# One loop of an expert layer: input load and choice of place ahead by a step, weight loads with a wait each

## The chip, the cores and the metric

The kernel runs on one core of one Trainium2 chip. The metric is the time of one execution in device microseconds (us). Everything is 32-bit floating point. The engines are named as in the profile: PE is the matrix engine (PEld is its weight load, PEq or PEldq its sequencer), DVE the vector engine, ACT the scalar engine, POOL the GpSimd engine, SP the engine that here only issues DMAs. A "q" behind an engine's name marks its sequencer, which waits, computes addresses and issues DMAs, in program order with the engine's own work.

## The reference, cut to what matters

The input is 4 sequences of 1024 tokens with 256 features. A state-space layer (projection, a short convolution, a scan in chunks, output projection) is followed by a layer of experts; both sit between layer norms and residual additions. The change touches only the routed experts:

```python
x = hidden_states.reshape(-1, 256)                     # 4096 tokens
probs = softmax(x @ gate_w.T)                          # 64 experts
topk_w, topk_idx = top_k(probs, 6); topk_w /= sum(topk_w)
combine = sum(one_hot(topk_idx, 64) * topk_w[..., None], axis=1)
h = silu(einsum('th,eih->tei', x, experts_w1))         # 256 -> 176 for each expert
y = einsum('tei,ehi->teh', h, experts_w2)              # 176 -> 256
routed_out = einsum('teh,te->th', y, combine)
```

A token needs only its 6 experts, so the kernel computes 24,576 pairs of a token and an expert, sorted by expert.

## The kernel before, in words

The kernel is one launch with stages one after the other: `prepare` and `scan` (the state-space layer), `route` (router and shared expert, and each token's row scattered to its experts' pages in `x_rows`), `tables` (a list of tiles), `experts` (`p5_` tiles in the source, `p_` in the profile), and `combine` (the six results of a token added). `experts` is the stage of the change.

**Tiles.** The pairs of one expert are cut into tiles of 128 rows; an expert has a few tiles, and a tile n belongs to one expert. A row of `x_rows` has 256 features and, behind them, 18 numbers: the token's six experts, the six places of their results, and the six weights. The loop of each engine takes four tiles a round (`WIDE = 4`), its body written out for q = 0 to 3 with n = 4·round + q. `rounds` comes from a table, so each engine's loop has a branch back once in four tiles. What a step of one engine waits for, it waits for in program order: everything behind the wait on that engine stands too.

**One step of each engine**, at tile n:

- PE (lines 1547 to 1604): `turn(n+3)` waits for the input load of tile n+3 and transposes it (line 1549); `up(n+2)` reads the tile's expert number from a table into registers (line 1500), waits for that expert's weights and for `xT`, and multiplies by w1 (line 1561); `turn_hidden(n+1)` transposes the hidden values (line 1571); `down(n)` multiplies by w2 (line 1579).
- DVE: `keep_xT(n+3)` (line 1608) moves the transposed input out of PSUM; `silu(n+2)` (line 1632); `targets(n)` (lines 1622 and 1626) makes the rows to scatter to, after the scatter of tile n-4 has landed; `pick(n+3)` (lines 1614 and 1616) chooses, of a row's six places and weights, the one of this expert. `pick(n+3)` waits until the results of tile n-1 are kept, since both use buffer (n+3) mod 4.
- ACT: `tanh(n+2)` (line 1661); `keep_hT(n+1)` (line 1666); the result of tile n times its weight, called `y_kept` (line 1684); then, after `pick` and `turn` of tile n+2 (their input buffer is free then), `load_x(n+6)`: it reads a page number (line 1655) and issues the DMA of 137 KB (line 1656).
- POOL: `scatter(n)` (line 1529) waits for `targets` and `y_kept`, and scatters the tile's 128 rows to `y_rows` by an indirect DMA.
- SP: `load(e)` loads w1 (line 1512) and w2 (line 1514) of expert e into buffer e mod 4. It waits (line 1510) until the last tile of expert e-4 has passed `down` (semaphore `y`, count `freed`), and until the loads of expert e-1 have landed (line 1511).

`done(n, back)` is the semaphore value that says that tile n-back has been done. In all these steps, PE's banks for the transposed input, the hidden values, the transposed hidden values and the result are two each.

Of the kernel before, what the change touches and what calls it, by code (L numbers as in the profile page):

```python
# [39 lines left out]
LEAD = 4  # L40
# [3 lines left out]
def done(n, back=0):  # L44

    return n + 1 + LEAD - back


def wait_alone(eng, sem, value, passed):

    eng.wait_ge(sem, value)
    eng.sem_inc(passed, 1)
# [1402 lines left out]
def experts(nc, once, c, tok, dram, x_rows, y_rows):  # L1460
# [8 lines left out]
    WIDE = 4  # L1469
# [5 lines left out]
    with loop_semaphores(nc, names) as s, ExitStack() as ctx:  # L1475
        def sb(name, shape, dt=F32):
            return ctx.enter_context(nc.sbuf_tensor(name, shape, dt))
# [14 lines left out]
        weight = sb("p5_weight", [128, WIDE, 1])  # L1492
# [10 lines left out]
        def rounds(eng):  # L1503
            return eng.value_load(tok["rounds"][0:1, 0:1], min_val=1, max_val=MAXT // WIDE)

        @block.sync
        def _(sp):
            def load(e):
                freed = sp.value_load(tok["freed"][0:1, bass.ds(e, 1)], min_val=0, max_val=MAXT)
                sp.wait_ge(s["y"], freed + LEAD)  # L1510
                sp.wait_ge(s["w_loaded"], 32 * e + LEAD)
                sp.dma_start(w1[:, bass.ds(e % WB, 1), :].rearrange("p a b -> p (a b)"),
                             dram["w1"][bass.ds(e, 1)].rearrange("a p b -> (a p) b")).then_inc(s["w_loaded"], 16)
                sp.dma_start(w2[:, bass.ds(e % WB, 1), :].rearrange("p a b -> p (a b)"),
                             dram["w2"][bass.ds(e, 1)].rearrange("a p b -> (a p) b")).then_inc(s["w_loaded"], 16)

            with sp.Fori(0, WB) as e:
                load(e)

            with sp.Fori(WB, NE) as e:  # L1520
                load(e)
            sp.wait_ge(s["w_loaded"], 32 * NE + LEAD)
# [76 lines left out]
        @block.vector  # L1599
        def _(dve):  # L1600
            for q in range(WIDE):
                last = nc.vector.tensor_scalar(to[:, q], c["blank"][:, q:q + 1], -1.0, None, ALU.add)
            last.then_inc(blank_targets, 1)

            def keep_xT(n, q):
                dve.wait_ge(s["turned"], done(n))
                dve.wait_ge(s["h"], done(n, 2))
                nc.vector.tensor_copy(xT[:, q % 2], ps_x[q % 2][:, 0:KH * TILE]).then_inc(s["xT"], 1)  # L1608

            def pick(n, q):  # L1610

                expert = tok["expert"][:, bass.ds(n, 1)]
                dve.wait_ge(s["y_kept"], done(n, WIDE))
                nc.vector.scalar_tensor_tensor(picked[:, q, 0], xe[:, q, H:H + TOPK], expert, xe[:, q, H + TOPK:H + 2 * TOPK],
                                               ALU.is_equal, ALU.mult, accum_out=target_f[:, q]).then_inc(s["target"], 1)
                nc.vector.scalar_tensor_tensor(picked[:, q, 1], xe[:, q, H:H + TOPK], expert, xe[:, q, H + 2 * TOPK:ROW],
                                               ALU.is_equal, ALU.mult, accum_out=weight[:, q]).then_inc(s["weight"], 1)

            def targets(n, q, round_of_q):

                dve.wait_ge(s["target"], done(n))
                nc.vector.scalar_tensor_tensor(blank[:, q], target_f[:, q], 0.0, c["blank"][:, q:q + 1], ALU.is_equal, ALU.mult)\
                    .then_inc(s["target_kept"], 1)
                dve.wait_ge(s["target_kept"], done(n))
                dve.wait_ge(y_scattered[q], 16 * round_of_q + 16)
                nc.vector.scalar_tensor_tensor(to[:, q], blank[:, q], -1.0, target_f[:, q], ALU.add, ALU.add)\
                    .then_inc(s["targets"], 1)

            def silu(n, q):
                dve.wait_ge(s["tanh"], done(n))  # L1630
                dve.wait_ge(s["h_turned"], done(n, 2))
                nc.vector.scalar_tensor_tensor(hh[:, q % 2], th[:, q % 2], 1.0, ps_h[q % 2][:, 0:EI], ALU.add, ALU.mult)\  # L1632
                    .then_inc(s["silu"], 1)

            keep_xT(0, 0)
            pick(0, 0)
            keep_xT(1, 1)
            pick(1, 1)
            silu(0, 0)
            keep_xT(2, 2)  # L1640
            pick(2, 2)
            silu(1, 1)
            with dve.Fori(0, rounds(dve)) as it:
                for q in range(WIDE):
                    n = WIDE * it + q
                    keep_xT(n + 3, (q + 3) % WIDE)
                    silu(n + 2, (q + 2) % WIDE)
                    targets(n, q, it)
                    pick(n + 3, (q + 3) % WIDE)

        @block.scalar
        def _(act):
            def load_x(n, q):

                page = act.value_load(tok["page"][0:1, bass.ds(n, 1)], min_val=0, max_val=PAGES * PAGE // 128 - 1)
                act.dma_start(xe[:, q], pages[bass.ds(page, 1)].rearrange("a p r -> (a p) r")).then_inc(s[f"x_loaded{q}"], 16)

            def tanh(n, q):
                act.wait_ge(s["h"], done(n))
                act.wait_ge(s["silu"], done(n, 2))  # L1660
                nc.scalar.activation(th[:, q % 2], ps_h[q % 2][:, 0:EI], ACT.Tanh, scale=0.5).then_inc(s["tanh"], 1)  # L1661

            def keep_hT(n, q):
                act.wait_ge(s["h_turned"], done(n))
                act.wait_ge(s["y"], done(n, 2))
                nc.scalar.activation(hT[:, q % 2], ps_t[q % 2][0:EK, 0:2 * TILE], ACT.Copy).then_inc(s["hT"], 1)  # L1666

            for n in range(WIDE):
                load_x(n, n)
            tanh(0, 0)  # L1670
            for n in range(2):
                act.wait_ge(s["weight"], done(n))
                act.wait_ge(s["turned"], done(n))
                load_x(n + WIDE, n)
            tanh(1, 1)
            keep_hT(0, 0)
            with act.Fori(0, rounds(act)) as it:
                for q in range(WIDE):
                    n = WIDE * it + q
                    tanh(n + 2, (q + 2) % WIDE)  # L1680
                    keep_hT(n + 1, (q + 1) % WIDE)
                    act.wait_ge(s["y"], done(n))
                    act.wait_ge(y_scattered[q], 16 * it + 16)
                    nc.scalar.activation(ys[:, q], ps_y[q % 2][:, 0:H], ACT.Identity, scale=weight[:, q]).then_inc(s["y_kept"], 1)  # L1684
                    act.wait_ge(s["weight"], done(n + 2))
                    act.wait_ge(s["turned"], done(n + 2))
                    load_x(n + 2 + WIDE, (q + 2) % WIDE)
            n_rounds = rounds(act)
            for q in range(WIDE):
                wait_alone(act, s[f"x_loaded{q}"], 16 * n_rounds + 16 + (16 if q < 2 else 0) + LEAD, s["act_passed"])  # L1690
# [226 lines left out]
```

## Time and profile before

| | us |
|---|---|
| median of 3 runs (lowest, highest) | 1799.32 (1797.64, 1809.03) |
| the profiled execution's own time | 1804.54 |
| its span, first to last instruction | 1802.7 |
| the experts' loop, from the first to the last product with w2 | 1140.3 to 1679.6 |

The profile shows one execution. The span is what the views divide; the execution's own time is 1.8 us longer. The expert stage is 30% of the span, and it is the only one in which an instruction of the change runs. What comes ahead of it ends before about 1128 us, and what comes after it (`combine`, from about 1687 us) starts when the last scatter has landed. In the timeline, consecutive equal instructions are merged into one row with their number (x4), and the number in brackets is the idle time of the engine just before, with the event that ended it. The ends of matmuls are modelled, so intervals are better read from start to start.

### The profile page before, as it was taken

How to read it: one execution, taken by the hardware profiler on the slowest of the kernel's cores; microseconds unless marked ns; L12 is line 12 of the kernel's file. 1: busy time of each engine (PE TensorE's matmuls, PEld its weight loads, DVE VectorE, ACT ScalarE, POOL GpSimd, SP SyncE). 2: the span in 40 equal slices, each digit the busy share in tenths (PEclk: the TensorE clock that was granted, in tenths of full speed). 3: DMA queues.
4: the chain of work that ended last, by engine and by line, in shares of the span. 5: the costliest groups of instructions: out<-in, count | busy, mean ns of one | idle time of the engine just before them, and what ended most of it. 6: DMA issues, size and time to landing. Idle time of an engine off the chain costs nothing. (4 is left out here: it accounts for less than half of the span.)

```text
span 1802.7 us, 42551 instructions
## 1 busy us (share of the span) xinstructions
PE 1468.6 (81%) x11754; PEld 1128.5 (63%) x11755; DVE 1178.7 (65%) x4493; ACT 789.1 (44%) x2166; POOL 655.5 (36%) x680
## 2 busy tenths in 40 slices
PE   4759999999999999955867740788888988889797
PEld 3547777777677777733444520677777777777686
DVE  3348998989989889847788852455555555555222
ACT  3536666665666565522323110344444444444111
POOL 5221322223222233202677775344333444443100
PEclk9969999999999899866978875899999999999899
DMA  4122222332223322201232332545445555554585
GB/s 131 46 94 95 93 93 93 118 114 93 93 93 122 110 93 93 94 25 56 87 127 100 109 110 84 166 152 160 154 149 161 155 165 157 159 155 136 205 295 201
DMA packets 103877, 222.55 MB, mean 123 GB/s; under 512 B 18706, under 2 KB 62356, under 8 KB 103828
## 3 DMA queue, kind: packets, MB, share of 16 engines
q1 hardware_dynamic: 47056, 127.15, 21.9%
q0 software_dynamic: 20352, 57.37, 8.4%
q10 hardware_dynamic: 36420, 37.44, 7.7%
q8 instruction: 23, 0.38, 0.1%
q14 instruction: 26, 0.21, 0.0%
HBM read 97.51 MB, written 124.39 MB: 123 GB/s over the span
## 5 line engine op out<-in xcount | busy, mean ns | idle before, releaser
L1529 POOL DMA_INDIRECT y_rows<-p_y,p_to x228 | 218.6, 959 | 329.6 <-ACT p_y L1684 293.6
L1579 PE MATMUL p_y<-p_w,p_hT 88*128 x912 | 235.5, 380 | 0.0
L1561 PE MATMUL p_h<-p_w,p_xT 128*128 x920 | 192.2, 332 | 50.1 <-DVE p_xT L1608 25.8
L1324 POOL DMA_INDIRECT x_rows<-row,scatter_to x192 | 189.4, 986 | 100.0 <-issue 56.5
L1661 ACT ACTIVATE p_th<-p_h 128x176 f32<-128x176 f32 x230 | 72.9, 317 | 331.8 <-PE p_h L1561 318.9
L1632 DVE SCALAR_TENSOR_TENSOR p_h<-p_th,p_h 128x176 f32<-128x176 f32 x230 | 77.7, 338 | 201.5 <-ACT p_th L1661 200.9
L704 POOL TENSOR_TENSOR small<-small,c_minus_half 128x1 f32<-128x1 f32 x32 | 17.6, 550 | 498.5 <-DVE small L823 498.5
L1561 PEld LDWEIGHTS p_h<-p_w,p_xT 128*128 128x128 f32 x920 | 138.6, 191 | 82.6 <-issue 79.1
L640 ACT ACTIVATE xbd<-xdt 32x128 f32<-32x128 f32 x512 | 157.1, 307 | 68.1 <-DVE xdt L770 62.5
L1579 PEld LDWEIGHTS p_y<-p_w,p_hT 88*128 88x128 f32 x912 | 155.4, 190 | 12.5
L724 DVE SCALAR_TENSOR_TENSOR acc<-xw,c_conv_w,acc 128x128 f32<-128x128 f32 x480 | 146.8, 356 | 22.5 <-ACT acc L609 17.9
L698 POOL TENSOR_TENSOR v<-r_dAp,c_until 128x512 f32<-128x512 f32 x128 | 149.1, 1194 | 0.0
L1549 PE MATMUL p_turn<-c_ident,p_xe 128*128 128x128 f32 x462 | 92.3, 281 | 52.1 <-DMA p_xe<-x_rows 51.8
L1684 ACT ACTIVATE p_y<-p_y,p_weight 128x256 f32<-128x256 f32 x228 | 107.9, 473 | 44.5 <-PE p_y L1579 41.0
L500 PE MATMUL ring<-v,c_later 128*128 128x512 f32 x256 | 124.7, 611 | 0.4 <-DVE v L785 0.4
L1608 DVE COPY p_xT<-p_turn 128x256 f32<-128x256 f32 x231 | 97.7, 423 | 31.3 <-PE p_turn L1549 19.0
L1549 PEld LDWEIGHTS p_turn<-c_ident,p_xe 128*128 128x128 f32 x462 | 62.1, 143 | 89.1 <-DMA p_xe<-x_rows 71.1
L785 DVE TENSOR_TENSOR v<-ring,cbm 128x512 f32<-128x512 f32 x128 | 85.7, 689 | 25.6 <-ACT ring L631 21.2
L1734 PE MATMUL p_total<-p_y,c_ident 128*128 128x256 f32 x384 | 89.4, 383 | 0.0
L1571 PE MATMUL p_ht<-c_ident,p_h 128*88 128x128 f32 x458 | 87.9, 274 | 0.0
L1666 ACT ACTIVATE p_hT<-p_ht 88x256 f32<-88x256 f32 x229 | 85.6, 374 | 0.3
L631 ACT ACTIVATE ring<-ring 128x512 f32<-128x512 f32 x128 | 73.8, 609 | 19.7 <-PE ring L500 19.6
(252 smaller groups left out, 3042.4 us busy)
## 6 DMA issues: line engine op xcount, KB each, us to landing
x_rows<-fill SPq DMA_DIRECT2D x128, 479.5 KB, 5.1
p_xe<-x_rows ACTq DMA_DIRECT2D x234, 137.0 KB, 2.2
p_y<-y_rows SPq DMA_DIRECT2D x32, 768.0 KB, 5.6
p_w<-in_w SPq DMA_DIRECT2D x128, 176.0 KB
p_x<-in_x SPq DMA_DIRECT2D x16, 512.0 KB, 3.8
xin<-in_x SPq DMA_DIRECT2D x32, 128.0 KB, 2.1
out<-p_res ACTq DMA_DIRECT2D x8, 512.0 KB, 3.2
y_rows<-p_y,p_to POOLq DMA_INDIRECT x228, 2.4
```

The lines of the kernel that those rows point to most:

```text
L500: nc.tensor.matmul(ring[ch % 2][:], c["later"][:], v[:, q, ch].rearrange("p a b -> p (a b)"), start=True, stop=True).then_inc(s[f"d{ch}"], 1)
L640: last = nc.scalar.activation(xbd[CH * h:CH * h + CH, q, ch, :, P * h:P * h + P], src, ACT.Copy)
L698: last = nc.gpsimd.tensor_tensor(v[:, q, ch], dA[:, :, None].to_broadcast([128, HG, CH]), c["until32"][:, None, :].to_broadcast([128, HG, ...
L724: last = nc.vector.scalar_tensor_tensor(acc[:, b], xw[:, q, b, :, k:k + HALF], c["conv_w"][:, b, k:k + 1], acc[:, b], ALU.mult, ALU.add)
L1324: nc.gpsimd.indirect_dma_start(tok["x_rows"], bass.IndirectOffsetOnAxis(ap=tok["scatter_to"][:, r, t, k:k + 1], axis=0), tok["row"][:, r, ...
L1529: pool.indirect_dma_start(y_rows, bass.IndirectOffsetOnAxis(ap=to[:, q], axis=0), ys[:, q], None)\
L1549: last = nc.tensor.transpose(ps_x[q % 2][:, k * TILE:(k + 1) * TILE], xe[:, q, k * 128:(k + 1) * 128], c["ident"][:])
L1561: last = nc.tensor.matmul(ps_h[q % 2][:, 0:EI], xT[:, q % 2, k * TILE:(k + 1) * TILE], w1[:, bass.ds(buffer, 1), k * EI:(k + 1) * EI].rear ...
L1579: last = nc.tensor.matmul(ps_y[q % 2][:, 0:H], hT[:, q % 2, k * TILE:(k + 1) * TILE], w2[:, bass.ds(buffer, 1), k * H:(k + 1) * H].rearran ...
L1608: nc.vector.tensor_copy(xT[:, q % 2], ps_x[q % 2][:, 0:KH * TILE]).then_inc(s["xT"], 1)
L1684: nc.scalar.activation(ys[:, q], ps_y[q % 2][:, 0:H], ACT.Identity, scale=weight[:, q]).then_inc(s["y_kept"], 1)
L1734: last = nc.tensor.matmul(total[g % 4][:, t], c["ident"][:], yg[:, n % WIDE, k, :], start=False, stop=(k == TOPK - 1))
```

## The change

Three edits, all in `experts`:

- On ACT, the block "wait for `weight` and `turned` of tile n+2, then `load_x(n+6)`" moves from the end of step n to its start, ahead of `tanh(n+2)`. The code ahead of the loop, which loads tiles 0 to 5, stays as it is.
- On DVE, `pick(n+3)` moves from the end of step n to a place between `keep_xT(n+3)` and `silu(n+2)`, with a wait ahead of it for `targets(n-1)`, which reads the values that `pick(n+3)` writes over.
- On SP, the load of w1 waits for `h` (the product with w1 of the last tile of expert e-4) in place of `y`; the wait for `y` now stands between the loads of w1 and w2.

```diff
@@ -1507,10 +1507,11 @@
         def _(sp):
             def load(e):
                 freed = sp.value_load(tok["freed"][0:1, bass.ds(e, 1)], min_val=0, max_val=MAXT)
-                sp.wait_ge(s["y"], freed + LEAD)
+                sp.wait_ge(s["h"], freed + LEAD)
                 sp.wait_ge(s["w_loaded"], 32 * e + LEAD)
                 sp.dma_start(w1[:, bass.ds(e % WB, 1), :].rearrange("p a b -> p (a b)"),
                              dram["w1"][bass.ds(e, 1)].rearrange("a p b -> (a p) b")).then_inc(s["w_loaded"], 16)
+                sp.wait_ge(s["y"], freed + LEAD)
                 sp.dma_start(w2[:, bass.ds(e % WB, 1), :].rearrange("p a b -> p (a b)"),
                              dram["w2"][bass.ds(e, 1)].rearrange("a p b -> (a p) b")).then_inc(s["w_loaded"], 16)
 
@@ -1644,9 +1645,10 @@
                 for q in range(WIDE):
                     n = WIDE * it + q
                     keep_xT(n + 3, (q + 3) % WIDE)
+                    dve.wait_ge(s["targets"], done(n, 1))
+                    pick(n + 3, (q + 3) % WIDE)
                     silu(n + 2, (q + 2) % WIDE)
                     targets(n, q, it)
-                    pick(n + 3, (q + 3) % WIDE)
 
         @block.scalar
         def _(act):
@@ -1677,14 +1679,14 @@
             with act.Fori(0, rounds(act)) as it:
                 for q in range(WIDE):
                     n = WIDE * it + q
+                    act.wait_ge(s["weight"], done(n + 2))
+                    act.wait_ge(s["turned"], done(n + 2))
+                    load_x(n + 2 + WIDE, (q + 2) % WIDE)
                     tanh(n + 2, (q + 2) % WIDE)
                     keep_hT(n + 1, (q + 1) % WIDE)
                     act.wait_ge(s["y"], done(n))
                     act.wait_ge(y_scattered[q], 16 * it + 16)
                     nc.scalar.activation(ys[:, q], ps_y[q % 2][:, 0:H], ACT.Identity, scale=weight[:, q]).then_inc(s["y_kept"], 1)
-                    act.wait_ge(s["weight"], done(n + 2))
-                    act.wait_ge(s["turned"], done(n + 2))
-                    load_x(n + 2 + WIDE, (q + 2) % WIDE)
             n_rounds = rounds(act)
             for q in range(WIDE):
                 wait_alone(act, s[f"x_loaded{q}"], 16 * n_rounds + 16 + (16 if q < 2 else 0) + LEAD, s["act_passed"])
```

## Rows read from the trace of the kernel before

**Rows 1.** Windows, stretch 1140 to 1680: busy of each engine (instructions), clock, DMA share.

```profile
1140.00:1680.00 540.00, 480.33 (x2732) 393.21 (x2730) 298.44 (x1820) 239.37 (x683) 217.57 (x227) 1.00 0.51 155
```

**Rows 2.** Source view of line 1579: duration ns min/median/max, first and last start.

```profile
L1579 PE MATMUL p_y<-p_w,p_hT x912: 377/379/631, 1140.3 to 1679.6; 88*128 x183
```

**Rows 3.** Timeline around an expert change: start us, duration us, engine, line, idle before it.

```profile
1300.67 0.47 ACT L1684 ACTIVATE p_y<-p_y,p_weight 128x256 f32<-128x256 f32 x1
...
1300.98 0.36 SPq L1512 DMA_DIRECT2D p_w<-in_w  x1
...
1301.46 0.35 ACTq L1656 DMA_DIRECT2D p_xe<-x_rows  x1
1301.54 0.37 SPq L1514 DMA_DIRECT2D p_w<-in_w  x1
...
1302.32 0.32 ACT L1661 ACTIVATE p_th<-p_h 128x176 f32<-128x176 f32 x1 [1.18 <-PE p_h L1561]
...
1304.00 1.03 PE L1579 MATMUL p_y<-p_w,p_hT 88*128 x4
...
1304.87 0.41 PE L1549 MATMUL p_turn<-c_ident,p_xe 128*128 128x128 f32 x2
...
1305.05 0.23 DVE L1614 SCALAR_TENSOR_TENSOR p_picked<-p_xe,expert 128x6 f32<-128x6 f32 x1
...
1305.35 0.42 DVE L1608 COPY p_xT<-p_turn 128x256 f32<-128x256 f32 x1
...
1305.99 0.86 PE L1561 MATMUL p_h<-p_w,p_xT 128*128 x4 [0.71 <-DVE p_xT L1608]
```

**Rows 4.** Timeline, the tiles right after it.

```profile
1306.90 1.03 PE L1579 MATMUL p_y<-p_w,p_hT 88*128 x4
...
1307.23 0.34 DVE L1632 SCALAR_TENSOR_TENSOR p_h<-p_th,p_h 128x176 f32<-128x176 f32 x1 [1.47 <-ACT p_th L1661]
...
1307.77 0.38 PE L1549 MATMUL p_turn<-c_ident,p_xe 128*128 128x128 f32 x2
...
1307.97 0.47 ACT L1684 ACTIVATE p_y<-p_y,p_weight 128x256 f32<-128x256 f32 x1 [0.49 <-PE p_y L1579]
1307.99 0.76 PE L1561 MATMUL p_h<-p_w,p_xT 128*128 x4
...
1308.77 0.34 ACTq L1656 DMA_DIRECT2D p_xe<-x_rows  x1
1308.81 1.03 PE L1579 MATMUL p_y<-p_w,p_hT 88*128 x4
...
1309.28 0.32 ACT L1661 ACTIVATE p_th<-p_h 128x176 f32<-128x176 f32 x1 [0.84 <-PE p_h L1561]
...
1309.87 0.47 ACT L1684 ACTIVATE p_y<-p_y,p_weight 128x256 f32<-128x256 f32 x1
```

**Rows 5.** Source view of line 1656: issue to landing, all; then the load of 1301.46.

```profile
DMA to landing us min/median/max: 2.0/2.2/4.1
...
DMA to landing us min/median/max: 3.3/3.3/3.3
```

**Rows 6.** Timeline of ACT where its loop branches back (line 1677).

```profile
1425.43 0.47 ACT L1684 ACTIVATE p_y<-p_y,p_weight 128x256 f32<-128x256 f32 x1
...
1427.08 0.32 ACT L1661 ACTIVATE p_th<-p_h 128x176 f32<-128x176 f32 x1 [1.18 <-PE p_h L1561]
```

**Rows 7.** Source view of line 1655: the page number read by ACT's sequencer.

```profile
L1655 ACTq TENSOR_LOAD <-page x234: 273/278/776, 1128.3 to 1680.1; - x117
```

**Rows 8.** The page: the weight loads, DMA issues, count and KB of one.

```profile
p_w<-in_w SPq DMA_DIRECT2D x128, 176.0 KB
```

**Rows 9.** Waits of SP, all of the run: line, releaser, us in total, times, longest.

```profile
SPq L1511 <- PE p_y L1579: 351.3, 60, 7.6
```

**Rows 10.** Source views: who waited for w2's loads (line 1514); landing of line 1529's scatters.

```profile
  PE p_h L1561: 4.2, 8
...
DMA to landing us min/median/max: 2.4/2.4/3.6
```

## The prediction

> **What bounds the kernel now.** All three edits lie in the experts' loop, so I read that stage first by windows, then by its cadence, then in the timeline. From 1140 to 1680 us PE is busy 480 of 540 us at full granted clock (1.00, the 2.4 GHz level), with the DMA engines busy half the time [rows 1]. That looks like a bound by PE, but the ends of matmuls are modelled, so I go by starts. The 912 products with w2 are four for each of 228 tiles; their starts run from 1140.3 to 1679.6 [rows 2], which is 539.3 us over 227.75 tiles, **2.37 us a tile**. A tile in which nothing stands takes 1.91 us on PE (1306.90 to 1308.81 [rows 4]). So 0.46 us a tile, 104 us in all, is waiting.
>
> Where does it wait? In the timeline around a change of expert [rows 3, 4], one tile takes 2.90 us, from 1304.00 to 1306.90. Its `turn` begins at 1304.87 and `up` only at 1305.99, 1.12 us later; in the tight tile after it the same distance is 0.22 us (1307.77 to 1307.99). The row names `xT` as the releaser, but that is not it: the `xT` that `up(n+2)` needs is the one of the step before. By the code, PE's sequencer stands at `turn`'s wait for the input load, and the reading of the expert's number and the buffer's address stand behind this wait. When the input is early they run beside the four products of `down`; when it is late, PE stands for 0.90 us more than the lateness itself. So **an input must land some 0.9 us before PE is free, or PE waits**.
>
> The input is late because of when it is issued. A load takes 2.2 us to land, at worst 4.1; the one issued at 1301.46, between w1 (1300.98) and w2 (1301.54), took 3.3 [rows 3, 5], and `turn` took it up at 1304.87. Without any stall, `y_kept` starts 1.07 us after its `down` (1306.90 to 1307.97) and the load is issued 0.80 later (1308.77) [rows 4]; `turn(n+6)` comes 0.87 us into the third step, 2·1.91 + 0.87 after `down(n)` starts. That leaves 4.69 − 1.87 = **2.82 us** from issue to use, against 2.2 + 0.9 = 3.1 us wanted, and 4.2 beside weights. So an ordinary tile is a little short, and one or so per expert a lot.
>
> **The change part by part.**
>
> *The input load, moved on ACT.* In the cycle of ACT it stays between `y_kept` of one tile and `tanh` of the next: same place, same reading of the page number, same single DMA, nothing new in front of anything. What changes is that it is the load of a tile one further on. Issue to use grows by one tile: at ACT's pace below to 3·1.985 + 0.87 − 1.87 = **4.96 us**. That is over 4.2 and about the 4.1 + 0.9 of the worst landing. I take PE's waits for inputs as gone. Its new condition is `weight` and `turned` of n+2 (then still picked at the end of DVE's step), now a step earlier.
>
> *`pick`, moved on DVE.* Same four instructions, no more of them. It now comes between `xT` and `silu`. After the turn of 1304.87, `xT` runs 1305.35 to 1305.77; `pick` held DVE 0.30 us before it let the next go (1305.05 to 1305.35); so it would be over by about 1306.1, and `silu` waited until 1307.23, on `tanh` [rows 3, 4]. It goes into a hole (1.47 us of idle there), and costs nothing on a path; in a tight tile `tanh` ends about 0.5 us earlier in relation to `turn`, and a margin of some 0.5 us is left. Were that gone, each 0.1 us would delay `silu`, but `turn_hidden` uses it only behind the next `up`. `pick`'s wait for `y_kept` of n−1 is met before, since ACT runs `tanh(n+2)` after it anyhow. The added wait for `targets(n-1)` is for DVE's own work of the step before, with `xT` (0.42 us) between: nothing. What is queued behind `pick` is `silu`, whose waiter is PE, and `targets`, whose waiter is POOL's scatter; scatters land in 2.4 us, at most 3.6 [rows 10], and are waited for four tiles later, 7.9 us.
>
> *w1 and w2.* 128 issues of 176 KB, two for each of 64 experts [rows 8]. SP waited 351 us for `y` [rows 9], so it has time, and only its own next load is queued behind the added wait. w1 goes up to two tiles (4 us) earlier, w2 hardly differs. PE's wait put down to w2 was 4.2 us in total [rows 10]: gain from 0 to 4; w2's time is what PE waits for, so I take 0. Of more weight is what the pair does to ACT. From `y_kept` to the next `tanh` ACT takes 1.31 us (1307.97 to 1309.28), but 1.65 (1300.67 to 1302.32) where SP issued w2 0.08 us after ACT began its own issue [rows 3, 4]: 0.34 us more. After the change w2 is the first thing behind the wait for `y`, so near the place of today's w1, 0.48 us ahead of ACT's issue, and w1 comes after an `up`. Both could miss ACT's issue, or w1 could hit it. Bounds: 0, or 0.34·60/228 = 0.09 us a tile (the 60 pairs after the first four), or twice that. I take half of one, **0.045**.
>
> **What is late next: ACT.** With inputs early, ACT's own cycle decides. `y_kept` to `y_kept` takes 1.90 us without slack (1307.97 to 1309.87 [rows 4]), as long as PE's 1.91. And once in four tiles its branch back adds 1.65 − 1.31 = 0.34 us (1425.43 to 1427.08, no weights near [rows 6]). The branch will stand between `y_kept` and the load instead of between load and `tanh`; the sequencer does all of it one after the other, so it stays in the cycle. (4·1.90 + 0.34)/4 = 1.985 us a tile. This needs the page number's reading at its present 0.278 us, which the 1.31 contains [rows 7]. The Trainium skill (DMA: Bandwidth & Descriptors, Latency and other measured facts) gives a `tensor_load` a floor of about 600 ns; as an estimate by that page the cycle would be 0.32 us longer, 2.31 us a tile, 1786 us in all. The trace disagrees: median 278 ns, minimum 273.
>
> **The sum.** 1.985 + 0.045 = 2.03 us a tile, times 227.75 = 462.3 us, for 539.3 now: 77 us off. The profiled execution, 1804.5 us, would take 1727.5. It is 5.2 us over the median of the runs, which carries no such loss in the stage that I know of, so I take the 77 off the median: 1799.3 − 77 = **1722 us**. `combine` starts when the last scatter has landed, so the gain passes through whole.
>
> **The rivals.**
>
> *Half the gain: the weights still hit twice.* w1 and w2, apart, each delay ACT by 0.34 us: 2·0.09 = 0.18, 2.165 us a tile, 493 us, 46 us off: **1753**. For it: the 1.65 us beside w2; ACT has no slack to swallow it. Against: w2 alone should come ahead of ACT's issue. Two input loads per expert would then land late rather than one. The Trainium skill (DMA: Bandwidth & Descriptors, Issuing engines are not separate DMA queues) says the same of any split: transfers of all issuers share the same 16 DMA engines and interleave. The load of 3.3 us agrees.
>
> *PE is the bound.* The branch hides beside `y_kept`, ACT is never behind, and tiles take 1.91 to 1.95: 435 to 444 us, 95 to 104 off: **1700**. For it: the row of 1.90 us shows ACT just keeping up. Against: PE's own branch, and rows 6.
>
> *Slower: the pick closes a ring.* `load_x` now stands ahead of `tanh(n+2)` with its wait for a `pick`, and `pick` ahead of `silu` with its wait for `y_kept`. If a pick came after ACT reached the load, ACT would stand, then `tanh`, `silu`, `down` and `y_kept` one after the other: 0.47 (`y_kept`) + 0.30 (pick) + 0.80 (load) + 0.51 (to `tanh`) + 0.59 (to `y_kept`) = 2.67 us a tile, 608 us, 69 us slower: **1868**. It decides where a pick ends more than about a tile later than I reckon. Against: the wait is for the pick of the previous step, so the ring spans two tiles, 1.3 us each.
>
> *Not what it says.* The load's wait holds it back to where it is issued now (pick still late), and late inputs stay: 0 to 10 us off, **1795**. The same comes out if a step of ACT's sequencer, the page number's reading above all, lasts longer where more is in flight: its longest was 0.776 us, and 0.3 us more on every tile (2.28) would leave 20 us. Its median speaks against that; 0.01 of the chance of this case is for it.
>
> **Chances.** My forecast 0.62; half the gain 0.17; PE the bound 0.12; no change 0.05; slower 0.04. Range: from PE's bound at 1.92 (1701) to the half gain with 2 us for the runs' scatter (1755); outside it are the last two and little else. Under 1% (18 us), a measurement of this kernel can hardly tell a difference from none. Faster by over 1%: 0.91; within: 0.05; slower: 0.04.
>
> **What will show it.** Right: `turn` to `up` near 0.22 to 0.3 us in nearly all tiles; issue of an input to its `turn` near 5 us; starts of line 1579 spread over some 462 us; `y_kept` to `tanh` still 1.31, 1.65 at the branch; PE's idle before `turn` on DMA nearly nil. Half: many intervals of 1.65 beside a weight issue. Slower: ACT's `tanh` or its load released by `pick`. I'd be wrong altogether if PE's 0.9 us between `turn` and `up` stayed although inputs are early, for then it isn't the sequencer's work that the late input exposes.

## The result, and the profile after

The changed kernel takes **1731.4 us** (median of 4 runs, 1730.7 to 1731.7) against 1801.7 for the kernel before (4 runs): a ratio of 0.9605, 95% interval 0.9572 to 0.9639, or 70 us. The forecast was 77 us off and 1722, in a range of 1701 to 1755. The profiled execution took 1731.17 us. Two executions below, one of `load_pick` and one of `after_act_plus`, took about twice the time of the others (3649.6 and 3525.1 us), for a reason that was not looked into, so they stand in no number here and each of the two kernels has a second run whose profile is read.

The experts' loop of the changed kernel, in the source view of `down`, now line 1580 (columns as in [rows 2]):

```profile
L1580 PE MATMUL p_y<-p_w,p_hT x912: 377/379/471, 1134.8 to 1606.5; 88*128 x183
```

The same kernel by windows (columns as in [rows 1]), the loop as one window:

```profile
1135.00:1606.00 471.00, 462.04 (x2726) 395.36 (x2725) 291.38 (x1821) 235.17 (x681) 216.66 (x226) 1.00 0.59 178
```

And its list of waits, over the loop, for `up` on PE (engine, tile and line, releaser, us in total, times, longest):

```profile
PEld p_h L1562 <- issue: 29.0, 95, 0.7
...
PE p_h L1562 <- issue: 4.7, 20, 0.4
...
PE p_h L1562 <- DMA p_w<-in_w: 0.2, 1, 0.2
```

The loop lasts 471.7 us where it lasted 539.3 [rows 2], 2.07 us a tile for 2.37, and PE is busy 98% of it. No wait of PE for `p_xe`, the input, is left. What is left is almost all "issue", time in which the engine waited for nothing that the profile shows. Busy for 98% doesn't mean that the array is the limit, since the ends of its products are modelled: 227.75 tiles at the 1.91 us of [rows 4] would take 435 us, so 37 us of standing are still in the 471.7. Of the 73 us between the two profiled executions 67.6 are in the loop; 5.5 are ahead of it, where nothing was changed (1140.3 against 1134.8 for its first product), and 0.3 behind it. That first product came anywhere from 1131.8 to 1145.9 in the kernels below, so I compare loops, and totals only where a few us don't matter.

Two steps of the changed loop, the first with the branch back in it (timeline; start us, duration us, engine, line, idle before it):

```profile
1348.24 1.03 PE L1580 MATMUL p_y<-p_w,p_hT 88*128 x4
...
1348.27 0.35 ACTq L1658 DMA_DIRECT2D p_xe<-x_rows  x1
...
1349.10 0.38 PE L1550 MATMUL p_turn<-c_ident,p_xe 128*128 128x128 f32 x2
...
1349.30 0.47 ACT L1689 ACTIVATE p_y<-p_y,p_weight 128x256 f32<-128x256 f32 x1
...
1349.66 0.86 PE L1562 MATMUL p_h<-p_w,p_xT 128*128 x4 [0.17 <-issue]
...
1350.57 1.03 PE L1580 MATMUL p_y<-p_w,p_hT 88*128 x4
...
1350.98 0.32 ACT L1663 ACTIVATE p_th<-p_h 128x176 f32<-128x176 f32 x1 [1.20 <-DVE p_picked L1617]
...
1351.44 0.39 PE L1550 MATMUL p_turn<-c_ident,p_xe 128*128 128x128 f32 x2
...
1351.72 0.47 ACT L1689 ACTIVATE p_y<-p_y,p_weight 128x256 f32<-128x256 f32 x1 [0.16 <-PE p_y L1580]
1351.73 0.86 PE L1562 MATMUL p_h<-p_w,p_xT 128*128 x4
```

`turn` follows `down` by 0.87 us both times: the input is there. In the step with the branch `up` comes 0.56 us after `turn`, in the next 0.29, where a step that stands nowhere has 0.22. And in the second of the two `y_kept` (1351.72) waited for PE (0.16 us), not PE for ACT. The name `p_picked` behind ACT's idle time is only the last semaphore ahead of the load: it had come long before, and the 1.20 us is the sequencer's branch, reading and issue. Over tiles 8 to 225 the means by step, from the starts of `down`, and the median from an input's issue to its `turn`:

```
                                q=0    q=1    q=2    q=3    mean  turn to up  issue to turn
before                          2.62   2.41   2.22   2.27   2.38  0.54        3.70
changed                         2.32   2.07   1.92   1.99   2.07  0.33        5.03
```

### The profile page after: what moved, and what is told of

Read it like the earlier page. It is cut to its first block and busy times, and to the rows that moved or that the text cites. A ratio compares the mean times of both kernels' runs of the same rounds, so it can differ in the third digit from the quotient of the medians.

```text
span 1729.3 us, 42722 instructions
## 1 busy us (share of the span) xinstructions
PE 1444.2 (84%) x11754; PEld 1125.1 (65%) x11755; DVE 1172.8 (68%) x4493; ACT 784.8 (45%) x2166; POOL 655.5 (38%) x680
## 5 line engine op out<-in xcount | busy, mean ns | idle before, releaser
L1550 PEld LDWEIGHTS p_turn<-c_ident,p_xe 128*128 128x128 f32 x462 | 66.1, 144 | 63.2 <-DMA p_xe<-x_rows 40.3
```

What stands on the lines that cost most here:

```text
L1550: last = nc.tensor.transpose(ps_x[q % 2][:, k * TILE:(k + 1) * TILE], xe[:, q, k * 128:(k + 1) * 128], c["ident"][:])
```

## The experiments

The loops, from the source view of `down` in each profile: first and last of 912 starts.

```
kernel                loop us   total us (median)
before                539.3     1801.7
changed               471.7     1731.4
weights_only          495.9     1758.2
load_pick(_again)     470.3     1735.4, 1729.2
load_only             594.4     1854.5
before_read_first     488.4     1752.9
act_plus(_again)      474.3     1737.7, 1736.6
after_pe_plus         596.9     1856.3
after_read_first      474.7     1729.4
after_pairs           468.4     1736.7
pairs_load_pick       465.2     1733.5
pairs_hidden_q0       502.1     1770.6
```

### The edits apart

**load_pick**: the changed kernel without its third edit.

```diff
-                sp.wait_ge(s["h"], freed + LEAD)
+                sp.wait_ge(s["y"], freed + LEAD)
                 sp.wait_ge(s["w_loaded"], 32 * e + LEAD)
                 sp.dma_start(w1[...
-                sp.wait_ge(s["y"], freed + LEAD)
                 sp.dma_start(w2[...
```

> The changed kernel with SP's load as it was before: both weight loads behind the wait for y, back to back. It tells what the third edit is worth. My theory: the moved input load does the work, since issue to use grows from 3.7 to about 5 us, which bears even a landing of 3.3 us beside the weight pair; the pair goes on delaying ACT by 0.34 us once per expert, of which ACT's slack takes about 0.1. Expected 3 to 12 us slower than the changed kernel (1734 to 1743), the experts' loop 475 to 484 us for 471.7. Rival 1, the weights' edit carries the gain: over 1765. Rival 2, the edit is worth nothing or costs: 1728 to 1732.

> The same kernel as load_pick, for a profile in the usual state of the chip. By now SP's edit alone is known to give 42 us, by landing input loads sooner (3.3 us beside the pair, 2.2 and 2.5 beside w1 and w2 apart). My theory: with the load moved, that no longer matters, as inputs have about 5 us; what is left of SP's edit is ACT's 0.34 us beside w2. The experts' loop 474 to 482 us for 471.7 of the changed kernel, PE never waits for an input, issue to landing beside the pair still 3.3 us. Rival, landing still matters: turn to up above 0.6 us beside the pairs.

It took 1735.4 and 1729.2 us, ratios to the kernel before 0.9624 (0.9589 to 0.9659) and 0.9614 (0.9579 to 0.9649): no different from the changed kernel's 0.9605. The loop is 470.3 us, 1.4 shorter than the changed kernel's, where I expected 3 to 12 longer at first, and 474 to 482 later. From the source view of its input load (profile of `load_pick_again`), issue to landing over the whole run and from 1300 to 1340:

```profile
DMA to landing us min/median/max: 2.1/2.2/4.2
...
DMA to landing us min/median/max: 2.2/2.6/4.2
```

Loads beside the pair land as late as ever (3.25 us, median of 60), and PE never waits for one. **With the load a tile earlier, the weights' edit is worth nothing.** The 0.34 us of ACT beside w2, on which I had built the expected loss, is not there: where both weight loads are issued between `y_kept` and `tanh` and no branch is near, ACT takes 1.34 us (median of 41), and 1.33 where none is.

**weights_only**: the kernel before with the third edit alone.

> The kernel before with SP's edit alone (w1 behind h, w2 behind y). My theory: an input load beside a single weight load lands in some 2.7 us rather than 3.3, but there are two such per expert, and inputs are still used 2.8 to 4 us after issue with 0.9 us of PE's reading behind a late one. Expected 0 to 15 us faster than before (1785 to 1801). Rival, the weights' edit carries the gain: under 1750. Rival, two late inputs instead of one: 5 to 20 us slower.

It took 1758.2 us, ratio 0.9762 (0.9731 to 0.9793): 42 us faster, nearly three times my bound of 15. The landings in the traces (the 60 pairs after the first four, medians) tell why:

```
input load issued            before   weights_only   changed
beside w1 and w2             3.33     -              -
beside w1 alone              -        2.21           2.30
beside w2 alone              -        2.51           2.51
beside neither               2.15     2.12           2.15
over 2.8 us (of 226)         65       5              15
```

An input beside the pair is held up by 1.2 us, beside w1 alone by 0.1, beside w2 alone by 0.4. The Trainium skill (DMA: Bandwidth & Descriptors, Queues, rings and completion order) has each DMA engine go round the queues it has work for, a packet at a time. The first and last rows agree that a load shares with what is in flight.

The table doesn't show that the number of weight loads alone makes the difference, for the order changed with it. Before, the input was issued 0.48 us behind w1 and 0.07 ahead of w2 (medians). In `weights_only` it comes 0.41 us ahead of w1 and 0.66 behind w2. And in `load_only` below, w1 and w2 are still a pair, the input is issued 0.41 us ahead of w1, and it lands in 2.25 us. So a load ahead of the pair is hardly held up, and the 3.3 us belong to a load issued just behind w1. The two routes to an input in time, sooner issue (about 5 us instead of 3.7) and quicker landing, do the same job: in the traces of `weights_only` and `load_pick_again` no `turn` comes later than 0.92 us after its `down`, and before there were 44. Each alone gives 68 or 42 us, both give 70, not 110.

**load_only**: the kernel before with the load moved on ACT, the pick left at the end of DVE's step.

> The kernel before with ACT's edit alone: the input load ahead of tanh(n+2), the pick left at the end of DVE's step. My theory: this closes the ring of one tile that I named as the slower rival: pick(n+2) releases the load, 1.25 us to tanh(n+2), 0.35 to silu, then targets and pick(n+3), 0.9: about 2.5 us a tile, plus 0.34 at each branch, 2.5 to 2.6 in all. The experts' loop 570 to 593 us, the kernel 1830 to 1855, slower than before; ACT's tanh released by the pick in nearly all tiles. Rival, the load alone does it and the pick's place does not matter: 1730 to 1740.

1854.5 us, ratio 1.029 (1.0255 to 1.0325), the loop 594.4 us: 55 us slower than before, as expected to within a microsecond or two of the range's ends. One turn of the ring, in the timeline of `load_only`:

```profile
1302.25 0.22 DVE L1616 SCALAR_TENSOR_TENSOR p_picked<-p_xe,expert 128x6 f32<-128x6 f32 x1
...
1303.33 0.35 ACTq L1656 DMA_DIRECT2D p_xe<-x_rows  x1
...
1303.78 0.32 ACT L1661 ACTIVATE p_th<-p_h 128x176 f32<-128x176 f32 x1 [1.96 <-issue]
...
1304.13 0.34 DVE L1632 SCALAR_TENSOR_TENSOR p_h<-p_th,p_h 128x176 f32<-128x176 f32 x1 [1.23 <-ACT p_th L1661]
...
1304.84 0.22 DVE L1616 SCALAR_TENSOR_TENSOR p_picked<-p_xe,expert 128x6 f32<-128x6 f32 x1
```

Pick, load, `tanh`, `silu`, and the next pick 2.59 us after the first. The rows never name the pick as what released `tanh`, as I had expected them to (162 times it is "issue", 55 times PE's `turn`): the pick ends at 1302.47, and reading the page number and issuing come between. The order in time shows the ring. Here inputs are as early as in the changed kernel (5.03 us from issue to turn), and it is slower than with late ones. The pick's place is what makes the early load usable.

### Why a late input costs so much

**before_read_first**: the kernel before, and only this:

```diff
+                    read = expert_of(pe, n + 2)
                     turn(n + 3, (q + 3) % WIDE, it + (q + 3) // WIDE)
-                    buffer = up(n + 2, (q + 2) % WIDE)
+                    buffer = up(n + 2, (q + 2) % WIDE, read)
```

> The kernel before, with one thing changed on PE: the expert's number of tile n+2 is read into registers ahead of the transposes of tile n+3, not behind them. Inputs stay as late as before. My theory: a late input costs PE its lateness and 0.9 us, because the sequencer's reading stands behind the wait; read first, it costs the lateness alone. Turn to up falls from a mean of 0.54 us to 0.3 or less, the late inputs beside weights still cost about 0.5 us once per expert: 35 to 60 us faster than before (1742 to 1767). Rival, the 0.9 us is something else (xT, the weights): within 10 us of before.

1752.9 us, ratio 0.9722 (0.969 to 0.9754), 49 us faster, with every edit of the change left out. Turn to `up` is 0.31 us on the mean (0.54 before), and the inputs land as late as before (3.26 us beside a pair). `turn` is as late, too: what it starts later than 0.87 us after its `down` sums up to 19.0 us over tiles 8 to 224 before, and to 20.3 here, so all of the gain is behind it. A late one in PE's timeline of `before_read_first`:

```profile
1308.58 1.03 PE L1579 MATMUL p_y<-p_w,p_hT 88*128 x4
1309.78 0.44 PE L1549 MATMUL p_turn<-c_ident,p_xe 128*128 128x128 f32 x2 [0.17 <-DMA p_xe<-x_rows]
1310.17 0.86 PE L1561 MATMUL p_h<-p_w,p_xT 128*128 x4
```

`turn` comes 1.20 us after `down` (0.33 late), and `up` 0.39 after `turn` for 1.12 in [rows 3]. Where the reading stands can be seen, too: in the source view of line 1500 before, around the late input of [rows 3] and around the tight tile of [rows 4], and then in `before_read_first` for the late one above:

```profile
L1500 PEldq TENSOR_LOAD <-tile x1: 311/311/311, 1304.9 to 1304.9; - x1
...
L1500 PEldq TENSOR_LOAD <-tile x1: 297/297/297, 1306.7 to 1306.7; - x1
...
L1500 PEldq TENSOR_LOAD <-tile x1: 307/307/307, 1308.3 to 1308.3; - x1
```

The first begins with the late `turn` (1304.87), the second 1.1 us ahead of its `turn` (1307.77), the third 1.4 ahead of the late `turn` (1309.78). The 0.9 us was the sequencer's reading behind the wait; the `xT` named in that row was not it.

**after_read_first**: the same edit on the changed kernel.

> The changed kernel with PE's reading of the expert's number ahead of turn(n+3), as in before_read_first. With inputs on time nothing stands at turn's wait, so the place of the reading is worth nothing: within 5 us of the changed kernel (1726 to 1737). If it helps here by over 10 us, inputs are still late somewhere.

1729.4 us, ratio 0.962 (0.9592 to 0.9647), the loop 474.7: nothing, as expected where nothing stands at `turn`'s wait.

### What bounds the loop now

**after_act_plus** and **act_plus_again**: one copy more per tile on ACT.

```diff
+                    act.wait_ge(s["extra"], done(n, 2))
+                    nc.scalar.activation(extra[:, q % 2], c["ident"][:], ACT.Copy).then_inc(s["extra"], 1)
                     act.wait_ge(s["y"], done(n))
```

> The changed kernel with one instruction more per tile on ACT, a copy of 128x128 into a scratch tile between the copy of the hidden values and the result's (it adds 0.15 to 0.25 us to ACT's cycle; its output is used by nobody). Theory A, as in my prediction: ACT's cycle has no slack, every tile takes that much longer: 34 to 57 us slower than the changed kernel (1765 to 1788). Theory B: PE with its own sequencer is the bound, and ACT's cycle has about 0.1 us of slack a tile (the result's copy starts 0.37 us after the hidden values', and 0.26 where ACT is late): 5 to 30 us slower (1736 to 1761).

> The same kernel as after_act_plus, for a profile in the usual state: it took 4 to 8 us more than the changed kernel in all, not 34 to 57. Theory B: the loop 475 to 482 us, the result's copy 0.45 to 0.5 us after the hidden values', ACT's idle taken up. Rival: the copy costs nothing because it is short; then the distance between the two would be still 0.37 us.

ACT in the timeline of `act_plus_again`, one tile:

```profile
1400.14 0.37 ACT L1669 ACTIVATE p_hT<-p_ht 88x256 f32<-88x256 f32 x1
1400.40 0.30 ACT L1689 ACTIVATE p_extra<-c_ident 128x128 f32<-128x128 f32 x1
1400.60 0.47 ACT L1692 ACTIVATE p_y<-p_y,p_weight 128x256 f32<-128x256 f32 x1
```

1737.7 and 1736.6 us, ratios 0.9656 (0.9619 to 0.9693) and 0.9635 (0.9596 to 0.9674): 5 to 6 us slower in all, where theory A asked for 34 or more. The copy stands there in every tile, takes 0.20 us of ACT from start to start, and the loop grows from 471.7 to 474.3 us, 0.01 us a tile. ACT has slack. Its 1.90 us from `y_kept` to `y_kept` [rows 4] was PE's pace, not its own: the pair of starts 0.46 us apart here is 0.37 in the changed kernel and 0.26 where ACT is behind.

**after_pe_plus**: a second reading of the expert's number per tile on PE's sequencer.

```diff
+                pe.value_load(tok["tile"][0:1, bass.ds(n, 1)], min_val=0, max_val=NE * WB - 1)
                 e, buffer_2 = expert_of(pe, n)
```

> The changed kernel with a second reading of the expert's number per tile on PE's sequencer, 0.30 us and its gaps, some 0.4 us, its value used by nobody. Theory B, PE's sequencer bounds the loop (surely at the branch back, where turn to up is 0.46 us or more for 0.22): 0.2 to 0.4 us a tile, 45 to 90 us slower than the changed kernel (1776 to 1821). Theory A, ACT is the bound and PE's sequencer runs ahead: under 15 us slower.

1856.3 us, ratio 1.0341 (1.0305 to 1.0378), the loop 596.9: 125 us, **0.55 us a tile**, above my 0.2 to 0.4. I had counted the reading (0.30) and its gaps; with the register work and the assertion behind it, the start of the added reading lies 0.65 us ahead of the start of the next (median), so of 0.65 us more of the sequencer 0.55 come through. The array does nothing more. PE in its timeline, a step in which `turn` to `up` takes 1.24 us and a quiet one of 0.60:

```profile
1302.47 0.38 PE L1550 MATMUL p_turn<-c_ident,p_xe 128*128 128x128 f32 x2
1303.71 0.86 PE L1563 MATMUL p_h<-p_w,p_xT 128*128 x4 [0.86 <-DVE p_xT L1610]
...
1307.86 0.38 PE L1550 MATMUL p_turn<-c_ident,p_xe 128*128 128x128 f32 x2
1308.46 0.86 PE L1563 MATMUL p_h<-p_w,p_xT 128*128 x4 [0.22 <-issue]
```

The `xT` named behind the 0.86 us is again the one of the next tile and no wait of this `up`. So PE's sequencer decides. What it has extra at the branch, from the source views of the changed kernel:

```profile
L1500 PEldq TENSOR_LOAD <-tile x230: 297/304/682, 1126.2 to 1603.7; - x115
...
L1592 PEldq COMPARE_BRANCH  x57: 79/218/244, 1140.8 to 1605.6; - x57
```

**after_pairs**: two tiles' numbers in one table entry, read in steps q = 0 and 2. **pairs_load_pick**: the same without the third edit.

```diff
-                    buffer = up(n + 2, (q + 2) % WIDE)
+                    if q % 2 == 0:
+                        pair = pe.value_load(tok["pair"][0:1, bass.ds(2 * it + 1 + q // 2, 1)], min_val=0,
+                                             max_val=65535)
+                    buffer = up(n + 2, (q + 2) % WIDE, pair % 256 if q % 2 == 0 else pair // 256)
```

> The changed kernel with the expert numbers of two tiles in one table entry (made by four small DVE instructions between the stages), so that PE's sequencer reads a number twice in four tiles, not four times, in steps q = 0 and 2. A second reading per tile cost 0.55 us a tile (after_pe_plus), so PE's sequencer is the bound. Theory B, that holds downwards too, as far as the array's 1.91 us: q = 1 falls from 2.07 to 1.91, q = 0 from 2.3 to 2.1 to 2.25 with more lead, the loop 440 to 460 us for 471.7: 12 to 32 us faster than the changed kernel (1699 to 1719). Rival, ACT or the array holds the loop where it is: within 5 us.

> after_pairs with both weight loads behind y again (without the third edit). load_pick_again had a loop 2 us shorter than the changed kernel's. Theory: with inputs early the third edit is worth nothing: within 5 us of after_pairs. Rival: as tiles get shorter (1.95 us), inputs have only about 4.9 us and the landing of 3.3 beside the pair with PE's 0.9 shows again: 5 us or more slower than after_pairs.

1736.7 us (ratio 0.9641, 0.961 to 0.9672) and 1733.5 (0.9609, 0.9576 to 0.9642); loops of 468.4 and 465.2 us. A miss, and an instructive one. The steps of `after_pairs`, from its starts of `down`: 2.52, 1.90, 1.90, 1.92 us. Three of four are at the array's pace, as meant (q = 1, which read a number before and reads none now, fell from 2.07 to 1.90), and the fourth took most of the gain of 0.25 us a round back: it grew from 2.32 to 2.52. PE in the timeline of `after_pairs`, the step with the branch and the next:

```profile
1347.38 0.39 PE L1567 MATMUL p_turn<-c_ident,p_xe 128*128 128x128 f32 x2
1348.11 0.86 PE L1582 MATMUL p_h<-p_w,p_xT 128*128 x4 [0.34 <-DMA p_w<-in_w]
...
1349.89 0.38 PE L1567 MATMUL p_turn<-c_ident,p_xe 128*128 128x128 f32 x2
1350.11 0.76 PE L1582 MATMUL p_h<-p_w,p_xT 128*128 x4
```

The `p_w` in the first `up` is a weight load that landed in the gap, not a wait: in 41 of the 55 such steps the row says "issue", and the step is long there too (2.47 us on the mean). Means over the 55 branches, from PE's sequencer records, in us:

```
                                    changed   after_pairs
last up to the branch               0.65      0.66
the branch (COMPARE_BRANCH)         0.22      0.22
from it to the reading              0.32      0.32
the reading (TENSOR_LOAD)           0.34      0.43
from it to the next up              0.75      0.79
up to up                            2.26      2.42
```

Two things are to be seen. First, what grew is the reading itself, by 0.10 us (0.48 in the step above, in the first line below), and the arithmetic behind it, by 0.05, for the pair has to be taken apart. Why a reading takes longer at times was not found. Second, the branch comes no sooner after the last `up`, although the step of that `up` has no reading: time won in quiet steps is not there at the branch. The last two lines below show why, for the step ahead of the branch (source view of line 1598, which is `down`'s wait, and ACT's timeline):

```profile
L1617 PEldq TENSOR_LOAD <-pair x1: 482/482/482, 1346.8 to 1346.8; - x1
...
L1598 PEldq EVENT_SEMAPHORE  x1: 51/51/51, 1345.8 to 1345.8; - x1
...
1345.26 0.37 ACT L1691 ACTIVATE p_hT<-p_ht 88x256 f32<-88x256 f32 x1
```

The sequencer has the addresses of `up` by 1345.18, and its next record is this one, 0.15 us after ACT's copy of the hidden values (`hT`) ended at 1345.63. The distance is 0.15 to 0.16 us in all 108 tiles of `after_pairs` (every second one) whose wait has such a record, 54 of them just ahead of a branch, and the sequencer stood 0.67 us before it (median). **It can't run ahead of `down(n)`'s wait for `hT(n)`**, and branch, reading and address stand behind that wait, in a row. This is read from the traces; no run moved that wait. Without the third edit the loop was 3 us shorter here too. The totals are 2 to 5 us above the changed kernel's although the loops are shorter: in the profiled executions the first product comes later (1142.8 and 1145.9 for 1134.8 us), which varies from kernel to kernel, and the making of the pairs' table now stands ahead of it.

**pairs_hidden_q0**: `pairs_load_pick` with `turn_hidden` ahead of the reading and of `up` in step q = 0.

> pairs_load_pick with turn_hidden ahead of the reading and of up in the step behind the branch (q = 0) only. In after_pairs three of four tiles take the array's 1.90 us and all of PE's loss stands at the branch, where branch, reading and address take about 0.5 us more than the products that cover them. Theory B: 0.22 us more of products in front cover as much of it: q = 0 falls from 2.45 to 2.25 to 2.35, the loop from 464.5 to 453 to 460 us. Rival: turn_hidden then waits for silu, and step q = 0 stays at 2.45 or grows.

1770.6 us, ratio 0.982 (0.9796 to 0.9845), the loop 502.1: 37 us worse, and q = 0 at 3.14 us. The timeline of `pairs_hidden_q0`, a step with the branch:

```profile
1302.94 0.34 DVE L1658 SCALAR_TENSOR_TENSOR p_h<-p_th,p_h 128x176 f32<-128x176 f32 x1 [0.58 <-ACT p_th L1688]
1302.97 0.38 PE L1566 MATMUL p_turn<-c_ident,p_xe 128*128 128x128 f32 x2
...
1303.34 0.42 PE L1591 MATMUL p_ht<-c_ident,p_h 128*88 128x128 f32 x2
...
1304.57 0.71 PE L1581 MATMUL p_h<-p_w,p_xT 128*128 x3 [0.82 <-DMA p_w<-in_w]
```

`silu` ends at 1303.28, `turn_hidden` starts at 1303.34, a wait of some 0.15 us, and `up` comes 1.23 us later, for the reading stands behind that wait. It is the late input of the old kernel over again, at another semaphore. No kernel here beats the changed one by more than the runs can tell; `load_pick`, with less changed, equals it.

## Why the prediction was right, and where not

**The cadence.** 2.37 us a tile with 0.46 of waiting, and PE's waits gone with an early input: right. Issue to turn came out at 5.03 us (forecast 4.96).

**The 0.9 us behind a late input**: right, and shown by `before_read_first`.

**`pick` into DVE's hole, the added wait at nothing**: right; in the changed loop `silu` still waits for `tanh` (0.60 us in the step after the branch), and the slower rival is `load_only`, the change without this edit. That ring took 2.61 us a tile, near the 2.67 that I gave mine, but it is another one: mine went over `y_kept` and `down`, and this one goes over `silu` and `targets` to a pick at the end of DVE's step. That the two numbers meet is luck.

**What is late next: ACT.** This step failed. I read 1.90 us from `y_kept` to `y_kept` as ACT's own minimum and laid ACT's branch on top, 1.985 us a tile. Both engines ran at 1.90 in that stretch, and a row can't tell who sets the pace; ACT's own is at most 1.78 (1.31 + 0.21 + 0.26). `act_plus_again` settles it. What stands at the branch is PE's sequencer, and for longer: by my sum the step with the branch takes 2.24 us and the others 1.90, and they took 2.32, 2.07, 1.92 and 1.99. So the floor was nearly right in size (2.07 for 1.985) on a wrong engine, which is luck. The rival "PE is the bound" had the engine and, at 1.91 to 1.95, missed the sequencer, which I had set aside with a clause.

**The weights.** This step failed as well. The 1.65 us of [rows 3], which I put down to w2's issue, held ACT's branch back, in the source view of line 1677 before:

```profile
L1677 ACTq COMPARE_BRANCH  x1: 50/50/50, 1301.9 to 1301.9; - x1
```

It lies between the load's issue (1301.46) and `tanh` (1302.32). Before, from `y_kept` to `tanh` with both weight loads issued in between and no branch, ACT took 1.31 us (median of 41), and 1.32 with neither. So the 0.34 us was the branch, counted a second time: the term of 0.045 us a tile (10 us in all) has no ground, and neither has the half-gain rival, which did not come. In the changed kernel ACT takes 0.1 us longer beside w1 (1.41) and none beside w2 (1.33). Without the term my sum is 452.1 us for the loop, 19.6 us under the measured 471.7, and 1712 in all. That the forecast missed by only 9 us is thus in part luck: a cost that isn't there covered half of what PE's sequencer costs above my floor.

The third edit's real lever, the landing of the input beside the pair, I had in a row (3.3 us) and used only as a margin. On its own it is worth 42 us. In this change the sum doesn't show it, since the moved load makes landing unimportant.

**A slip in the range.** PE's bound at 1.92 us a tile gives 437.3 us and 1697, not 1701. It changes nothing here.

## What to carry to other kernels

Where a transfer is just late, ask what the waiting sequencer still has to do behind the wait: here moving a register read ahead of it gave 49 us with the data as late as ever. Several ways to make the same datum earlier don't add up, so measure them apart; and an earlier issue needs every condition of it earlier too, or it closes a ring. When two engines show the same period, lengthen each by a known amount before you name the bound. And before you put a long interval down to an event beside it, look whether a loop's branch lies in it too. What keeps a sequencer from running ahead can be a wait of the kernel's own: look at what it stands at in the quiet steps.

## What the runs showed of the hardware that I had not expected

- PE's sequencer as a resource of its own: a second reading of 0.30 us, 0.65 with the register work around it, costs 0.55 us a tile in a loop whose array the profile shows busy 98% of the time, though no product was added.
- Such a reading is not of one length: 0.30 us in most tiles, 0.43 on the mean behind the branch of `after_pairs`, 0.75 at most there.
- A load of 137 KB lands 2.15 us after issue; 2.2 to 2.5 with one weight load of 176 KB beside it; 3.3 when it is issued 0.48 us behind the first of a pair, and 2.25 when issued 0.41 us ahead of that pair.
